# Scores of a second attention on four 64x64 quarters of TensorE, in units of four heads and half of the keys

## The edit

The unit is now four heads (two pairs) and half of the 1,500 keys, the second half with the 56 latent keys. Each head's 64 rows of the array and 64 of its columns form a quarter, so that a product of 64 x 56 weights takes one head, without zeros. A half has its own maximum per head; VectorE works out how far each lies below the larger one, ScalarE exponentiates that, and the two halves' sums and outputs are joined with these weights. GpSimd's copies of queries and latents fall away; it adds the two halves of each output instead. The diagonal of the weights moves from VectorE to ScalarE (new slot W), and a unit of the first half has three turns in place of four.

```diff
+HK = S // 2
+HALF_W = [HK // 2, (HK + Q) // 2]
+ROWS = 64 + Q
+QUAD = 4 * Q
 # TensorE
-            def scores_c(b, p):
-                if p == 0:
-                    pe.wait_ge(copies, 3 * (b.n + 1))
-                pe.wait_ge(add_done, NP1 * b.n + p + 1)
-                pe.wait_ge(exp1_done, NP1 * b.n + p)
-                for k in range(4):
-                    mm = pe.matmul(score4[0:112, k, 0:SB], qp[b.s][:, p, :], kr[b.s][:, p, k * SB:(k + 1) * SB],
-                                   start=True, stop=True)
+            def scores_c(b, u):
+                g, half = u // 2, u % 2
+                w = HALF_W[half]
+                pe.wait_ge(add_done, NP1 * b.n + 2 * g + 2)
+                pe.wait_ge(exp1_done, NP1 * b.n + u)
+                for k in range(2):
+                    start = half * HK + k * w
+                    keys = min(w, S - start)
+                    for c in range(2):
+                        for r in range(2):
+                            rows, a = slice(64 * r, 64 * r + 64), 2 * g + c
+                            mm = pe.matmul(score4[64 * c:64 * c + Q, 2 * r + k, 0:keys],
+                                           q1[rows, a, b.n * Q:(b.n + 1) * Q], kr[b.s][rows, a, start:start + keys],
+                                           start=True, stop=True)
+                    if keys < w:
                         ...
+                                mm = pe.matmul(score4[64 * c:64 * c + Q, 2 * r + k, keys:w],
+                                               q1[rows, a, b.n * Q:(b.n + 1) * Q],
+                                               kl[rows, a, b.n * Q:(b.n + 1) * Q], start=True, stop=True)
 # VectorE
+            def max_c(b, u):
+                g, half = u // 2, u % 2
+                dve.wait_ge(s_done, NP1 * b.n + u + 1)
+                dve.tensor_reduce(smax[0:ROWS, g, half, :],
+                                  score4[0:ROWS, :, 0:HALF_W[half]].rearrange("p (r k) w -> p r k w", r=2),
+                                  AX.XY, ALU.max, negate=True).then_inc(smax_done, 1)
+                if half:
                     ...                      # least = min of the two, below = least - smax: two tensor_tensor
-            def diag_c(b, h):
                 ...
+            def weigh_c(b, g):
                 ...                          # parts, whole, reciprocal, weight: four operations, each with a wait
             def finish_c(b, h, r):
                 ...
-                dve.tensor_tensor(pxa[:, heads, b.n, :], acc[:, part].rearrange("p (h q) -> p h q", h=4),
-                                  rb[:, part].rearrange("p (h q) -> p h q", h=4), ALU.mult).then_inc(pxa_done, 1)
+                if not b.first:
+                    dve.wait_ge(merged, 2 * b.n + h - 1)
+                dve.tensor_tensor(prod[h], acc[:, 0:2 * QUAD], rb[h], ALU.mult).then_inc(pxa_done, 1)
 # GpSimd
-            def copies_c(b):
                 ...
-            def latents_c(b):
                 ...
+            def merge_c(b, h):
+                pool.wait_ge(pxa_done, 2 * b.n + h + 3)
                 ...
+                pool.tensor_tensor(to, one, two, ALU.add).then_inc(merged, 1)
 # ScalarE
-            def exp_c(b, p):
                 ...
+            def exp_c(b, u):
+                g, half = u // 2, u % 2
+                w = HALF_W[half]
+                act.wait_ge(smax_done, NP1 * b.n + u + 1)
+                for r in range(2):
+                    ins = act.activation(prob[u % 2][0:ROWS, r, 0:2 * w].rearrange("p (k w) -> p k w", k=2),
+                                         score4[0:ROWS, 2 * r:2 * r + 2, 0:w],
+                                         ACT.Exp, bias=smax[0:ROWS, g, half, r:r + 1],
+                                         accum_out=rsum1[0:ROWS, b.s, g, half, r:r + 1])
                 ...                          # if half: away = exp(below)
+            def turn(b, u, q, use):
                 ...
+                for c in range(2):
+                    ins = act.activation(to.rearrange("p (k c q) -> p k c q", k=k, c=2)[:, :, c, :],
+                                         rows[:, :, 64 * c:64 * c + Q], ACT.Copy)
+            def wdiag_c(b, h):
+                act.wait_ge(weight_step, 4 * (2 * b.n + h + 1))
+                for k in range(4):
+                    ins = act.activation(
+                        wdiag[0:ROWS, k, :].rearrange("p (c q) -> p c q", c=2),
+                        ident[0:ROWS, 0:128].rearrange("p (c x) -> p c x", c=2)[:, :, 0:Q], ACT.Copy,
+                        scale=weight[0:ROWS, h, k // 2, k % 2:k % 2 + 1])
 # the lists: T03 and T23 fall away, W comes in; all else keeps its place
-         "S2", "T03", "K01", "T10", "P6", "P7", "T11", "K02", "P8", "T12", "K10", "E2", "P9", "T13", "K11",
-         "P10", "P11", "K12", "P12", "R"]
+         "S2", "K01", "T10", "P6", "P7", "T11", "K02", "P8", "T12", "K10", "E2", "P9", "T13", "K11",
+         "W", "P10", "P11", "K12", "P12", "R"]
-        "T33", "H4", "H5", "P10", "P11", "P12", "K32", "R"]
+        "T33", "H4", "W", "H5", "P10", "P11", "P12", "K32", "R"]
```

More of the change, by code:

```diff
@@ L82 @@
 EARLY = ["X0", "X1", "S1", "T00", "X2", "P0", "T01", "P1", "P2", "P3", "E1", "T02", "K00", "P4", "P5",
-         "S2", "T03", "K01", "T10", "P6", "P7", "T11", "K02", "P8", "T12", "K10", "E2", "P9", "T13", "K11",
-         "P10", "P11", "K12", "P12", "R"]
-LATE = ["S3", "T20", "K20", "K21", "T21", "P0", "P1", "P2", "E3", "T22", "P3", "K22", "P4", "H0", "T23",
+         "S2", "K01", "T10", "P6", "P7", "T11", "K02", "P8", "T12", "K10", "E2", "P9", "T13", "K11",
+         "W", "P10", "P11", "K12", "P12", "R"]
+LATE = ["S3", "T20", "K20", "K21", "T21", "P0", "P1", "P2", "E3", "T22", "P3", "K22", "P4", "H0",
         "P5", "S0", "P6", "T30", "H1", "K30", "T31", "H2", "P7", "P8", "T32", "K31", "E0", "H3", "P9",
-        "T33", "H4", "H5", "P10", "P11", "P12", "K32", "R"]
+        "T33", "H4", "W", "H5", "P10", "P11", "P12", "K32", "R"]
+HK = S // 2
+HALF_W = [HK // 2, (HK + Q) // 2]
+ROWS = 64 + Q
 ARENA = 41300
 RING = 15
-TURNS = 18
-HALF = H1 * Q // 2
+TURNS = 16
+QUAD = 4 * Q
 class Batch:
@@ L224, in build @@
         x_lo, at = carve(at, (S,), F16)
-        kr0, at = carve(at, (NP1, SK))
+        kr0, at = carve(at, (NP1, S))
         ux = []
@@ L241, in build @@
         late = at
-        kr1, at = carve(at, (NP1, SK))
+        kr1, at = carve(at, (NP1, S))
         prob = []
         for _ in range(2):
-            v, at = carve(at, (SK,))
+            v, at = carve(at, (2, HK + Q))
             prob.append(v)
-        prob_t, at = carve(at, (NC + 1, HQ1))
+        prob_t, at = carve(at, (2, NC, QUAD))
+        prob_l, at = carve(at, (2, QUAD))
+        rb, prod = [], []
+        rb.append(tmp[:, 0:2 * QUAD])
+        v, at = carve(at, (2 * QUAD,))
+        rb.append(v)
+        for _ in range(2):
+            v, at = carve(at, (2 * QUAD,))
+            prod.append(v)
         end_c = at
@@ L258, in build @@
         lat_nat = raw[:, 0:2, :].rearrange("p a b -> p (a b)").rearrange("p (b d) -> p b d", b=B)
[L259 to L269, removed]
+        smax, at = carve(at, (2, 2, 2))
+        rsum1, at = carve(at, (2, 2, 2, 2))
+        below, at = carve(at, (2, 2, 2))
+        away, at = carve(at, (2, 2, 2))
+        parts, at = carve(at, (2, 2))
+        least, at = carve(at, (2,))
+        whole, at = carve(at, (2,))
+        weight, at = carve(at, (2, 2, 2))
+        wdiag = nrm_t[:].rearrange("p (a b) -> p a b", a=4)
         stat_t, at = carve(at, (3, NC))
@@ L299, in build @@
         ring_full, rot_done = sem("ring_full"), sem("rot_done")
-        copies, lat_done, add_done = sem("copies"), sem("lat_done"), sem("add_done")
+        add_done, merged = sem("add_done"), sem("merged")
         s_done, smax_done, exp1_done = sem("s_done"), sem("smax_done"), sem("exp1_done")
@@ L303, in build @@
         pvc_done, pxa_done = sem("pvc_done"), sem("pxa_done")
-        rinv_done, diag_done = sem("rinv_done"), sem("diag_done")
+        below_step, away_done, weight_step, wdiag_done = (sem(f"{k}") for k in (
+            "below_step", "away_done", "weight_step", "wdiag_done"))
         block = ctx.enter_context(nc.Block())
@@ L333, in turn_at @@
                 return k if b.first else TURNS * b.n - 1 + k
-            return TURNS * b.n + 8 + k
+            return TURNS * b.n + 7 + k
         first_banks = max_bank + [banks[:, 4, :], banks[:, 5, :]]
@@ L565, in rotate_c @@
                 dve.tensor_tensor(ux[a % 2][:, cols_j], bank, sin_sb[:, cols_j], ALU.mult).then_inc(rot_done, 1)
[L567 to L570, removed]
-            def diag_c(b, h):
[L574 to L580, removed]
+            def max_c(b, u):
[5 more added lines that the diff above has]
+                if half:
+                    n = 2 * (2 * b.n + g)
+                    dve.wait_ge(smax_done, NP1 * b.n + u + 1)
+                    dve.tensor_tensor(least[0:ROWS], smax[0:ROWS, g, 0, :], smax[0:ROWS, g, 1, :], ALU.min)\
```

(126 more changed lines are left out.)

## The program it belongs to

```python
xn = layer_norm(ctx, gamma_x, beta_x);  ln = layer_norm(x, gamma_l, beta_l)
q = ln @ Wq                                  # 56 queries a batch
k = concat([rope(xn @ Wk), ln @ Wk])         # 1500 rotated keys and 56 of the latents
v = concat([xn @ Wv, ln @ Wv])
attn = softmax((q * 64**-0.5) @ k.T)         # per head, 56 x 1556
out = (attn @ v) @ Wo
```

## Baseline

| | us |
|---|---|
| median of 3 runs | 701.94 (694.75 to 703.42) |
| the profiled execution, own time | 700.57 |
| its span in the profile | 698.8 |
| PE busy | 586.5 (84%) |
| DVE busy | 515.3 (74%) |
| POOL busy | 356.4 (51%) |
| ACT busy | 328.8 (47%) |

### One profiled run, no edit

One profiled execution on the slowest core, in us unless ns is written; L12 is line 12 of the kernel. 1 busy time (PEld: TensorE's weight loads), 2 busy tenths in 40 slices (PEclk: granted clock), 3 DMA queues, 4 the chain that ended last, 5 costly groups with the idle time before them and its releaser, 6 DMA issues.

```text
span 698.8 us, 10031 instructions
## 1 busy us (share of the span) xinstructions
PE 586.5 (84%) x3787; PEld 376.0 (54%) x3787; DVE 515.3 (74%) x943; ACT 328.8 (47%) x570; POOL 356.4 (51%) x200
## 2 busy tenths in 40 slices
PE   1566999998999998863886899997999999999881
PEld 1323564645555454432344576675667667676661
DVE  6795788796978887976865787968568787975225
ACT  1312565545555555650244455646375564743400
POOL 7205666655666665633471726549173754747000
PEclk9957999999999999978879899999999999999995
DMA  5723222023202150021415126171342517133000
GB/s 142 175 65 107 104 57 53 17 67 126 73 6 64 29 127 1 2 88 44 102 44 133 44 67 155 44 178 44 93 113 57 137 45 177 44 93 85 0 1 13
DMA packets 20715, 52.70 MB, mean 75 GB/s; under 512 B 6444, under 2 KB 10348, under 8 KB 20668
## 3 DMA queue, kind: packets, MB, share of 16 engines
q1 hardware_dynamic: 18964, 42.85, 25.5%
q10 hardware_dynamic: 1704, 9.22, 4.3%
HBM read 16.42 MB, written 0.23 MB: 24 GB/s over the span
## 4 chain that ended last, share of the span: by engine, by line
PE 43%; DVE 23%; issue 8%; DMA 8%; ACT 7%; POOL 6%; SPq 5%; POOLq 0%; DVEq 0%; ACTq 0%
PE banks L1192 8%; DMA arena<-arena 6%; PE banks L995 6%; PE banks L1033 5%; POOL arena L879 4%; PE banks L1218 4%; PE banks L1137 4%; DVE arena L433 3%; PE banks L1017 3%; PE banks L982 3%; PE banks L979 3%; PE banks L1204 3%; SPq L763 2%; ACT ctx_nat L1321 2%; DVE arena L564 2%
## 5 line engine op out<-in xcount | busy, mean ns | idle before, releaser
L879 POOL TENSOR_TENSOR arena<-arena 128x1500 f32<-128x1500 f32 x32 | 109.2, 3415 | 149.1 <-DMA arena<-arena 149.1
L433 DVE TENSOR_REDUCE arena<-banks 112x1 f32<-112x500 f32 x192 | 124.4, 673 | 39.7 <-PE banks L995 38.8
L834 POOL TENSOR_TENSOR arena<-arena 125x896 f32<-125x896 f32 x48 | 100.0, 2084 | 41.5 <-ACT arena L1332 40.6
L1192 PE MATMUL banks<-arena 128*112 128x389 f32 x256 | 95.6, 517 | 5.2 <-ACT arena L1388 5.2
L1218 PE MATMUL banks<-arena 125*128 125x224 f32 x416 | 99.1, 357 | 1.0 <-DVE arena L586 1.0
L1395 ACT ACTIVATE arena<-banks 125x448 f32<-125x448 f32 x96 | 52.2, 544 | 91.7 <-PE banks L1204 91.5
L569 DVE TENSOR_REDUCE arena<-banks 112x1 f32<-112x1556 f32 x32 | 56.8, 1776 | 49.5 <-PE banks L1192 49.5
L1332 ACT ACTIVATE arena<-banks 125x896 f32<-125x896 f32 x96 | 87.7, 914 | 9.8 <-PE banks L1017 9.2
L564 DVE TENSOR_TENSOR arena<-banks,arena 128x500 f32<-128x500 f32 x96 | 64.4, 671 | 25.6 <-POOL arena L879 13.5
L1218 PEld LDWEIGHTS banks<-arena 125*128 125x128 f32 x416 | 74.2, 192 | 9.6 <-issue 1.3
L995 PE MATMUL banks<-arena 96*112 96x500 f16 x192 | 74.1, 420 | 5.9 <-DVE arena L479 3.6
(11 more groups left out here) (165 smaller groups left out, 865.2 us busy)
## 6 DMA issues: line engine op xcount, KB each, us to landing
arena<-arena SPq DMA_DIRECT2D x128, 187.5 KB, 3.4
arena<-arena SPq DMA_DIRECT2D x96, 93.8 KB, 2.2
ctx_nat<-in_ctx ACTq DMA_DIRECT2D x6, 672.0 KB
ctx_nat<-in_ctx ACTq DMA_DIRECT2D x4, 750.0 KB
ctx_nat<-in_ctx SPq DMA_DIRECT2D x2, 750.0 KB
arena<-in_ctx ACTq DMA_DIRECT2D x2, 750.0 KB
arena<-arena SPq DMA_DIRECT2D x12, 112.0 KB, 2.3
ctx_nat<-in_ctx SPq DMA_DIRECT2D x2, 672.0 KB
```

Of the source, the lines that this page charges most:

```text
L433: dve.tensor_reduce(max3[0:112, k // 3, k % 3:k % 3 + 1], bank[0:112, 0:NB], AX.X, ALU.max)\
L834: pool.tensor_tensor(psum[0:KP], pt[0][0:KP] if k == 1 else psum[0:KP], pt[c % RING_P][0:KP], ALU.add).then_inc(pooled, 1)
L879: pool.tensor_tensor(kr[b.s][:, a, 0:S], kr[b.s][:, a, 0:S], us[a % 2], ALU.add)\
L1192: mm = pe.matmul(score4[0:112, k, 0:SB], qp[b.s][:, p, :], kr[b.s][:, p, k * SB:(k + 1) * SB], start=True, stop=True)
```

## Timing with the edit

Slower: a run takes 7.3% more time than it did.

The kernel after takes 751.07 us (median of 4, 748.71 to 754.44) against 701.45 us before: ratio 1.0729, 95% interval 1.0646 to 1.0813. It is slower by about 50 us.

The account below looks back on a forecast made before the run. TensorE looked like the limit, with part of each 38.5 us batch waiting on other engines. Six steady batches 2 to 3 us longer (12 to 18 us), less 4 from the last batches, gave 712 us; range 680 to 736.

Parts of the forecast that it names:

- The price of a unit on quarters: Scores on TensorE, second attention: sixteen quarter records take 1.5 us a unit, between 1.2 and 2.05, against 2.79 before.
- the 38 us that it expected TensorE to save in all: Scores on TensorE: about 1.2 us saved a unit, 4.8 a batch, some 38 us in all.
- The wait: Next batch's first unit, ready at 428.01 us, must wait for the second pair's sum ending at 431.80, about 4 us.
- The third unit's meeting with the fourth pair's sum: Third unit also meets the fourth pair's sum, ending at 409.75 us, so the second unit's saving mostly waits.
- the sum behind the wait: Next batch's transposes start about 1.3 us later, then ScalarE takes 1.5 us longer; each steady batch 2 to 3 us longer.
- the order behind the unit: From the next batch's transposes on, ScalarE sets the order: 431.64 to 438.87 us before, now 1.5 us longer.
- The 5 us of added work a batch: ScalarE's extra work over twelve copies, four exponentials and two diagonals: estimated at 5 us more a batch.
- The last batches: End of the second attention: without preparation of a next batch, they give back 4 us.
- The other side of the forecast: TensorE's 4.8 us a batch brings rotations, swaps and sums forward; three stay over eight batches: 678 us; chance of faster 0.25.

## Afterwards

### Why the prediction was wrong

The main cause of the loss is the new dependence: a unit of scores now reads the keys of two pairs and waits for both of GpSimd's sums. With that wait put alone into the kernel before, it took 737.88 us, 5.5% more. With units that read one pair's keys twice, leave the other pair's out and wait for one sum, the kernel after took 713.02 us: 2.1% over the kernel before in place of 7.3%. The forecast was 712 us, with 680 to 736 as its range; the kernel took 751.07 us.

- The price of a unit on quarters was right. The forecast took 1.5 us for sixteen records, from the first attention's column tiles; a unit measured 1.49 us where nothing disturbed it, against 2.79 before. Of the 38 us that it expected TensorE to save in all, 29.5 came (95.6 us before, 66.1 after with the latent keys): at 1.49 us each the 32 units would take 47.7 us, but units behind stalls took up to 2.77, and together they took 61.7. The Trainium skill's page "TensorEngine Tiling (Array Packing)", under Key Properties, says that tiles operate independently and in parallel; the trace agrees, since the records last 607 ns each on average but sixteen take 1.49 us.
- The wait was named rightly: the next batch's first unit against the second pair's sum, about 4 us. It measured 4.85 to 6.32 us in five batches. The third unit's meeting with the fourth pair's sum came as well, with 0.48 to 1.76 us in four of them.
- The step that failed is the sum behind the wait: transposes that start about 1.3 us later, then 1.5 us of ScalarE's work, 2 to 3 us a batch in all. Measured, a batch became 7.9 us longer: 4.7 up to the next batch's first unit, 3.6 from there to the second unit, with little change elsewhere. Even by the forecast's own numbers, a start 3.8 us later and a unit 1.2 us shorter make 2.6 us, not 1.3. Two further terms were not in the sum. The stall halved the granted clock: the unit behind the wait took 2.77 us at 0.50 where it takes 1.49, so the saving that was set against the wait did not come there. And the path behind the unit went by VectorE: in the batch that starts at 401.10 us it spent 6.2 us on weighing operations of 4 and 2 elements a partition beside GpSimd before it came to the fourth pair's rotation, for which TensorE then waited 2.98 us.
- The forecast took the time at which the second pair's sum ends as fixed. In that same batch it ended 2.75 us later than before, counted from the batch's first context transpose (34.2 us against 31.4). That is not the new wait's doing: with units of one pair's keys it ended as late in that batch (34.4 us), and no unit of scores stood still for it. In both, the third unit had been held 2.2 us by the exponential. The new wait made the kernel depend on such lateness. That late third units carry the cost from batch to batch is not shown: with the wait put alone into the kernel before, a batch became 5.1 us longer, and the third unit waited for a sum in one of five batches.
- ScalarE was expected to set the order behind the unit. In the kernel after, taking its added work away left 742.51 us. Without the two-pair waits and the weighing, the same cut moved 716.36 us to 687.76. So ScalarE's two exponentials, two copies and four diagonal parts were worth about 29 us once nothing hid them, though some 11 of it, 2.2 a batch over five batches, lay before the third unit, where GpSimd's sum and VectorE's operations meet. The 5 us of added work a batch were near: ScalarE's busy time rose by 34.1 us (328.8 to 362.9), 4.3 a batch.
- VectorE's weighing was not priced at all. Leaving it out of the kernel after gave 739.94 us, a ratio of 1.058 in place of 1.073, with overlapping intervals; without the two-pair waits it gave nothing (716.36 against 713.02 us, intervals overlapping).
- The last batches, which were to give back 4 us, cost 10.9 us more (the last two, from the second unit of the seventh to the end). With the wait put alone into the kernel before they cost 6.0 more, and with ScalarE's added work taken out of the kernel after 4.8: both have a share there.
- The other side of the forecast, 678 us with the saved time carried forward, needed the waits to shrink. The kernel is 1.5% faster (687.76 us) only with the two-pair wait, the weighing and ScalarE's extra work all gone. What is left of the change then is the quarters, two turns fewer a batch and GpSimd's copies gone; which of them pays was not separated.

What stays open is which part of ScalarE's work costs most, since the exponentials, the copies and the diagonals were taken away together, and how much of its 29 us is only where GpSimd's sum falls. A list of slots that scores later, so that the sums are ready, was not tried.

### What to carry to other kernels

When a unit of work is regrouped, look first at what each unit now has to wait for: a larger group starts with its last input, and in a fixed list of slots everything behind it waits too. Price the wait together with the work behind it up to the next iteration, set a saving against it only once, and price the first work behind a stall at half the clock if the trace shows that the clock falls in such gaps. A saving on the busiest engine counts only after the work that it adds elsewhere has been laid beside the other engines' in the order of one batch.

### What the runs showed of the hardware

- Four 64x64 quarters, in four-byte floats and with different moving data in each, run nearly side by side: 1.49 us for sixteen records of 375 columns, against 2.79 us for eight of 389 columns with the whole array, half of whose weights were zero. With the same moving data in both column halves (units of one pair's keys) it is 1.49 us too.
- The size of a VectorE operation says little where GpSimd works beside it: 4 elements a partition took 2.81 us and 2 elements 3.35 us in the kernel after, each to the end of a GpSimd operation (442.60 and 445.98), while the same operations take 0.15 to 0.16 us undisturbed. Reciprocals, with one input, kept to 0.17 us. The Trainium skill's page "SBUF — State Buffer", under "SBUF: two separate sides", says that a VectorE operation with two SBUF inputs and a GpSimd operation that reads SBUF lock each other out for the whole instruction; the trace agrees, with the ends above.
- A gap of 4.85 us in TensorE's work at full clock was followed by 0.50 for the whole next unit (2.77 us); a gap of 3.89 us in the kernel before with the wait was followed by 0.50 for 5.5 us. In that kernel's next four batches, units behind gaps of 3.70 to 4.39 us took 4.22 to 4.39 us, between the 2.79 us of the full clock and the 5.50 of the half.
